# A four-layer sequence kernel on one core: the first batch's loads get a semaphore of their own, and DVE takes over GpSimd's low halves in the last attention body

## The chip, the cores and the metric

The kernel runs on 1 core of one Trainium2 chip. The metric is the device time of one execution in microseconds; lower is better. PE is TensorE, ACT is ScalarE, DVE is VectorE, POOL is GpSimd (it also issues indirect DMAs) and SP is SyncE, which here only issues DMAs.

## The reference

`x` has 8 batches of 512 rows of 128 numbers. Four sublayers follow, each closed by a layernorm of x plus its output:

```python
x = _layernorm(x + _L0_attn_ref(x, ...), axis=-1)   # windowed attention, 16 heads of 8
x = _layernorm(x + _L0_ffn_ref(x, ...), axis=-1)    # 16 experts, top 4, gelu
x = _layernorm(x + _L1_attn_ref(x, ...), axis=-1)   # linear attention with decay
x = _layernorm(x + _L1_ffn_ref(x, ...), axis=-1)    # 8 experts, top 2, silu
```

The attention is itself `residual + out` of a layernormed input with gamma and beta, and looks at 16 rows to each side. The router of the first expert layer is, for each row, `logits = -dist2(x, keys) + x @ rw.T + rb`; the kernel adds it as one product with `g_route = 2 * keys + rw` and one constant row `c_route = rb - |keys|^2`.

## The kernel before, in words

Every engine has its own hand-written instruction order, tied to the others by semaphores. The time falls into four stages: attention with routing (to about 305 us), the scatter of the last rows and the experts of the first layer (to about 600 us), the linear attention, and the experts of the second layer with the final sums. The change touches only the first of them and the scatter behind it.

**The start.** SP issues 13 loads on one queue (`LOADS`, line 441): the first batch's rows, the first constants, then small ones, `decay` and `log_alpha` last. All count on one semaphore `loaded`, and DVE, PE, ACT and POOL each wait for all 13. ACT issues four more loads (`loaded_act`). DVE zeroes `vf` (line 741), and then makes the routing constants (`keys2`, `g_route`, `c_route`, `fours`, `b2t`) before the first batch's statistics (`prep_stats(0)`, line 758) and its normalised rows (`prep_xhat(0)`). PE multiplies `keys2` (line 1422) and the two linear-attention weights (line 1423, whose result ACT scales into `wc`), and then transposes the first batch (`turn(0)`). ACT computes `dexp`, `alpha`, `dlog` and `wc`, and then `prep(0)`, which writes `xn_t`. Behind this PE projects (`project`), ACT and DVE split the results into a bf16 high and low half (`half`, `split_half`), PE spreads them into stacks which ACT and DVE copy out (`take_even`, `take_odd`), and PE makes the values (`values(0)`) and the first scores.

**The bodies.** `over_attention` runs one body for each batch, bodies 0 and 1 by hand, 2 to 5 in a loop, 6 and 7 by hand. A body has five windows `w`. In it DVE divides each window's result (`divide`, line 810), takes the maxima of scores (`max_of`, `split_max`, lines 790 to 800), and in window 0 also splits the next batch's projections (`split_half`) and computes the routing weights and slots of the batch before last (`weigh`, `place`, which ends by writing `sidx` and raising `slots_ready`). `nxt` says that there is a next batch; `prev == 2` that there are two before.

**What POOL does.** In windows 0 to 3 it makes the low half of one chunk of the expert weights (`w0_lo`, line 619; the high half is ACT's), in window 1 and 2 small reciprocal roots (`rstd_of_y`, `rstd_of`), in window 3 the low half of the previous batch's rows (`low_rows`, line 643). In windows 1 to 4 it also issues 16 indirect DMAs (`scatter`, line 636), each writing 128 rows of the batch before last to their experts' regions; each waits for `exp_done` of the running window's group (`paced_scatter`), the first also for `slots_ready` and for `x1_spread` (ACT's copies of the rows). After body 7 POOL scatters batch 6 and batch 7 with no pace, 16 DMAs each, with a root and `low_rows` of batch 7 between them. The experts begin once SP has seen every scatter land.

Of the kernel before, what the change touches and what calls it, by code (L numbers as in the profile page):

```python
# [22 lines left out]
P = 128  # L23
D = 128
# [93 lines left out]
def program(nc, x_in, w_all, wq_s, wk_s, wv_t, wo_t, gamma, beta, keys_t, rw_t, rb, b1, b2,  # L118
            w_write, w_read_t, decay, log_alpha, wr, const, const_b, out):
    ctx = ExitStack()  # L120
    with ctx:
# [8 lines left out]
        def sem(name):  # L130
# [187 lines left out]
        (loaded, loaded_act, loaded_later, hi_done, lo_done, pool_step, dve_step, routes_ready, init_done, var_ready, rstd_ready, gated, gated_high,  # L318
# [8 lines left out]
                "loaded loaded_act loaded_later hi_done lo_done pool_step dve_step routes_ready init_done var_ready rstd_ready gated gated_high "  # L327
# [94 lines left out]
        LOADS, LOADS_ACT, LOADS_LATER = 13, 4, 5  # L422
# [143 lines left out]
        def _(pool):  # L566
# [22 lines left out]
            pool.wait_ge(loaded_act, 16 * LOADS_ACT)  # L589
            for s in range(2):  # L590
                ins = pool.tensor_copy(w_once[:, s, :].rearrange("p (h d) -> p h d", d=HD),
                                       (wqs, wks)[s][:, :].rearrange("p (h x) -> p h x", x=4 * HD)[:, :, 0:HD])
            ins.then_inc(w_once_ready, 1)
            pool.wait_ge(loaded, 16 * LOADS)
# [118 lines left out]
            rstd_of(0)  # L713
            rstd_of(1)
# [24 lines left out]
        def _(dve):  # L739
            ch = Chain(dve, dve_step)  # L740
            dve.memset(vf[:, :, :, :, :], 0.0).then_inc(v_zero, 1)
            dve.wait_ge(loaded, 16 * LOADS)
            dve.wait_ge(init_done, 1)

            dve.tensor_tensor(keys2[:, :], keys_sb[:, 0, :], keys_sb[:, 0, :], ALU.mult).then_inc(keys_ready, 1)
            dve.scalar_tensor_tensor(out=g_route[:, :], in0=keys_sb[:, 0, :], scalar=2.0, in1=keys_sb[:, 1, :],
                                     op0=ALU.mult, op1=ALU.add)
            dve.wait_ge(routes_ready, 1)
            ch.link(dve.tensor_tensor(c_route[:, :], rb_sb[:, :], rt_lg[:, 0, :], ALU.subtract))
            dve.tensor_reduce(fours[:, :], ident[:, RING:P].rearrange("p (a b) -> p a b", b=RING)[:, :, 0], AX.X, ALU.add)  # L750
# [312 lines left out]
            def body(b, i, par, prev, nxt, nxt2):  # L1063
# [5 lines left out]
                for w in range(NW):  # L1069
# [59 lines left out]
            split_half(0, 1)  # L1129
            take_odd(0, 0, 1)  # L1130
# [5 lines left out]
            take_odd(0, 0, 7)  # L1136
            max_of(0, 0, 0)
# [728 lines left out]
```

## Time and profile before

| | us |
|---|---|
| median of 3 runs | 1002.17 |
| lowest, highest | 1000.47, 1005.12 |
| the profiled execution's own time | 1005.16 |
| its span, from first to last instruction | 1003.3 |
| mean granted TensorE clock over the span | 0.856 |
| PE, DVE, POOL, ACT busy | 737.3, 652.7, 548.0, 488.0 |

The profiled execution was as long as the slowest timed one. The busy times are over the whole span; no engine is busy throughout, so they say less than the rows of the stage in question. The granted clock is given as a share of 2.4 GHz; it has two levels, 1.0 and 0.5 (1.2 GHz), and a stretch between them holds some of both.

### The profile page before, as it was taken

How to read it: one execution, taken by the hardware profiler on the slowest of the kernel's cores; microseconds unless marked ns; L12 is line 12 of the kernel's file. 1: busy time of each engine (PE TensorE's matmuls, PEld its weight loads, DVE VectorE, ACT ScalarE, POOL GpSimd, SP SyncE). 2: the span in 40 equal slices, each digit the busy share in tenths (PEclk: the TensorE clock that was granted, in tenths of full speed). 3: DMA queues.
4: the chain of work that ended last, by engine and by line, in shares of the span. 5: the costliest groups of instructions: out<-in, count | busy, mean ns of one | idle time of the engine just before them, and what ended most of it. 6: DMA issues, size and time to landing. Idle time of an engine off the chain costs nothing.

```text
span 1003.3 us, 34835 instructions
## 1 busy us (share of the span) xinstructions
PE 737.3 (73%) x11638; PEld 601.2 (60%) x11639; DVE 652.7 (65%) x1988; ACT 488.0 (49%) x1174; POOL 548.0 (55%) x568
## 2 busy tenths in 40 slices
PE   2789889789987108999999991746664189999900
PEld 1466566566666107999899891634553179988900
DVE  4356667577756405777777775778775357777756
ACT  2355546456555105666666660223322257777713
POOL 1022176386568764677777772377767624445433
PEclk9799989899999558999999995776676589999965
DMA  7011121121222233343434433143332233222253
GB/s 219 2 45 35 29 73 53 39 82 50 65 68 76 69 111 81 77 87 80 89 84 87 90 66 127 51 131 100 108 104 73 86 63 67 63 53 55 51 162 99
DMA packets 135794, 78.97 MB, mean 79 GB/s; under 512 B 104338, under 2 KB 116793, under 8 KB 135696
## 3 DMA queue, kind: packets, MB, share of 16 engines
q1 hardware_dynamic: 121808, 50.97, 20.8%
q0 software_dynamic: 13312, 25.31, 8.0%
q8 instruction: 66, 1.08, 0.5%
q10 hardware_dynamic: 576, 1.34, 0.4%
q14 instruction: 32, 0.26, 0.1%
HBM read 32.34 MB, written 32.63 MB: 65 GB/s over the span
## 4 chain that ended last, share of the span: by engine, by line
PE 57%; DVE 13%; issue 12%; POOL 10%; ACT 3%; DMA 3%; SPq 1%; POOLq 0%; DVEq 0%; ACTq 0%
PE avbank L1676 7%; POOL xs L636 7%; PE proj L1676 7%; PE avbank L1527 4%; PE s L1655 3%; PE s L1656 3%; PE s L1657 3%; PE t L1656 3%; PE t L1655 3%; PE t L1657 3%; PE t L1721 3%; DVE nm L790 2%; PE t L1514 2%; PE proj L1433 2%; PE s L1477 2%
## 5 line engine op out<-in xcount | busy, mean ns | idle before, releaser
L702 POOL DMA_INDIRECT yt<-ysb,to_now x224 | 229.1, 1023 | 162.6 <-ACT ysb L1307 87.4
L636 POOL DMA_INDIRECT xs<-x1p,sidx x192 | 187.6, 977 | 55.2 <-issue 48.2
L930 DVE CAST h_hi<-act_out 128x512 bf16<-128x512 f32 x152 | 70.5, 464 | 77.3 <-ACT act_out L1320 74.2
L1655 PE MATMUL s<-xt,w_hi 128*128 128x256 bf16 x296 | 81.8, 276 | 42.5 <-DMA xt<-xs 42.5
L931 DVE TENSOR_TENSOR h_lo<-act_out,h_hi 128x512 bf16<-128x512 f32 x152 | 106.3, 699 | 5.2
L619 POOL TENSOR_TENSOR w_lo<-w_raw,w_hi 128x512 bf16<-128x512 f32 (+1 forms) x32 | 37.1, 1158 | 112.5 <-ACT w_hi L1291 112.2
L1221 ACT ACTIVATE prob<-t 128x384 f32<-128x384 f32 (+1 forms) x160 | 73.1, 510 | 35.8 <-PE t L1514 35.7
L1676 PE MATMUL avbank<-w_hi,h_hi 128*128 x448 | 81.1, 220 | 1.3 <-issue 0.8
L1657 PE MATMUL s<-xt,w_lo 128*128 128x256 bf16 x296 | 81.9, 277 | 0.0
L1656 PE MATMUL s<-xt,w_hi 128*128 128x256 bf16 x296 | 81.9, 277 | 0.0
L1655 PE MATMUL t<-xt,w_hi 128*128 128x256 bf16 x296 | 81.3, 275 | 0.0
L1656 PE MATMUL t<-xt,w_hi 128*128 128x256 bf16 x296 | 81.2, 274 | 0.0
L1657 PE MATMUL t<-xt,w_lo 128*128 128x256 bf16 x296 | 81.1, 274 | 0.0
L1676 PE MATMUL avbank<-w_hi,h_lo 128*128 x448 | 79.4, 219 | 0.0
L1676 PE MATMUL avbank<-w_lo,h_hi 128*128 x448 | 79.3, 219 | 0.0
L1676 PE MATMUL proj<-w_hi,h_hi 128*128 x448 | 78.3, 219 | 0.6 <-DVE h_lo L941 0.5
L1676 PE MATMUL proj<-w_hi,h_lo 128*128 x448 | 78.1, 219 | 0.0
L1676 PE MATMUL proj<-w_lo,h_hi 128*128 x448 | 78.1, 219 | 0.0
L1320 ACT ACTIVATE act_out<-s,b_sb 128x256 f32<-128x256 f32 x152 | 59.6, 474 | 15.9 <-PE s L1657 15.5
L1320 ACT ACTIVATE act_out<-t,b_sb 128x256 f32<-128x256 f32 x152 | 59.5, 475 | 12.9 <-PE t L1657 12.6
L1527 PE MATMUL avbank<-prob,vf 128*32 128x96 f32 (+1 forms) x1280 | 61.8, 267 | 3.0 <-DVE ao_t L811 1.7
L1527 PE MATMUL avbank<-prob,one_of 128*32 128x96 f32 (+1 forms) x1280 | 60.1, 262 | 1.1 <-issue 1.1
(230 smaller groups left out, 2025.1 us busy)
## 6 DMA issues: line engine op xcount, KB each, us to landing
w_raw<-w_all SPq DMA_DIRECT2D x56, 256.0 KB
gat<-yt SPq DMA_DIRECT2D x8, 1024.0 KB, 5.8
gat<-yt SPq DMA_DIRECT2D x8, 512.0 KB, 4.2
yt<-ysb,to_now POOLq DMA_INDIRECT x224
xs<-tail_rows SPq DMA_DIRECT2D x24, 129.0 KB, 2.6
xs<-x1p,sidx POOLq DMA_INDIRECT x192, 2.8
out<-ow SPq DMA_DIRECT2D x8, 256.0 KB, 2.3
xt<-xs SPq DMA_TRANSPOSE x112
```

Of the source, the lines that this page charges most:

```text
L619: pool.tensor_tensor(w0_lo[:, bass.ds(at, CH)], w_raw[:, w % 2, :], w0_hi[:, bass.ds(at, CH)], ALU.subtract).then_inc(lo_done, 1)
L636: pool.indirect_dma_start(out=xs[n][:, :], out_offset=bass.IndirectOffsetOnAxis(sidx[:, par, at:at + 1], 0), in_=x1p[:, par, t, k, :], in_ ...
L702: pool.indirect_dma_start(out=yt[n][:, :], out_offset=bass.IndirectOffsetOnAxis(to_now[:, u, s:s + 1], 0), in_=ysb[:, u, s, :], in_offset= ...
L930: ch.link(dve.tensor_copy(h_hi[:, par, c, :], act_out[:, par, c, :]))
L931: dve.tensor_tensor(h_lo[:, par, c, :], act_out[:, par, c, :], h_hi[:, par, c, :], ALU.subtract).then_inc(split_done[n], 1)
L1221: nc.scalar.activation(prob[:, g, 0:width], t_bank[g % 2][:, 0:width], ACT.Exp, scale=SCALE).then_inc(exp_done, 1)
L1320: ins = nc.scalar.activation(act_out[:, par, c, :], h_bank[2 * par + c // 2][:, (c % 2) * TILE:(c % 2 + 1) * TILE], ACT.Gelu, bias=b1_sb[: ...
L1527: ins = pe.matmul(dst[32 * t:32 * t + 32, 0:nq], value_block(par, w, t, g) if dst is num_ps else ones, prob[:, g, t * nq:(t + 1) * nq], st ...
L1655: pe.matmul(dst, w_h, xt[:, u, 0, :], start=True, stop=False)
L1656: pe.matmul(dst, w_h, xt[:, u, 1, :], start=False, stop=False)
L1657: return pe.matmul(dst, w_l, xt[:, u, 0, :], start=False, stop=True)
L1676: ins = pe.matmul(dst, x[:, par, c, rows], w, start=(n == 1 and c == 0 and m == 0 and k == 0), stop=True, skip_group_check=True)
```

## The change

Semaphore `loaded` is cut into `loaded_x` (first batch's rows, first constants, gamma and beta, which now come first in SP's queue) and `loaded` (the other nine); `loaded_act` into `loaded_w` (the weights that `w_once` is made from) and the rest. The routing constants are made later on every engine. Only half of `vf` is zeroed at the start; the other half follows `split_half(0, 1)`. In the bodies, `split_half(b + 1, 1)` moves behind `weigh` and `place`. In body 7, and behind it, POOL makes no low halves: DVE makes four of weights (`low_weights`) and two of rows (`low_rows`).

```diff
-        LOADS, LOADS_ACT, LOADS_LATER = 13, 4, 5
+        LOADS_X, LOADS, LOADS_W, LOADS_ACT, LOADS_LATER = 4, 9, 2, 2, 5
...
# POOL
-            pool.wait_ge(loaded_act, 16 * LOADS_ACT)
-            for s in range(2):
...
+            pool.wait_ge(loaded_x, 16 * LOADS_X)
+            def weights_once():
+                pool.wait_ge(loaded_w, 16 * LOADS_W)
...
-                        if (w, g) == (3, 0) and prev:
+                        if (w, g) == (3, 0) and prev and nxt:
                             low_rows(0, b - 1, 1 - par)
...
-                    if w < CPB_0:
+                    if w < CPB_0 and nxt:
...
             rstd_of(0)
+            weights_once()
             rstd_of(1)
...
-            scatter(0, 0, 1, range(K0 // 2))
-            low_rows(0, B - 1, 1)
-            scatter(0, 0, 1, range(K0 // 2, K0))
+            scatter(0, 0, 1, range(K0))
# DVE
-            dve.memset(vf[:, :, :, :, :], 0.0).then_inc(v_zero, 1)
-            dve.wait_ge(loaded, 16 * LOADS)
+            dve.memset(vf[:, 0, :, :, :], 0.0).then_inc(v_zero, 1)
+            dve.wait_ge(loaded_x, 16 * LOADS_X)
...
+            def low_weights(c, k):
+                dve.wait_ge(hi_done, c + 1)
+                dve.wait_ge(lo_done, c)
+                apart(dve)
+                dve.tensor_tensor(w0_lo[:, c * CH:(c + 1) * CH], w_raw[:, k, :], w0_hi[:, c * CH:(c + 1) * CH],
+                                  ALU.subtract).then_inc(lo_done, 1)
+            def low_rows(b, par):
+                dve.wait_ge(x1_high, b + 1)
+                dve.tensor_tensor(x1p[:, par, :, 0, D:2 * D], x1f[:, :, :], x1p[:, par, :, 0, 0:D],
+                                  ALU.subtract).then_inc(x1_low, 1)
...
                         if nxt:
                             split_half(b + 1, 0)
-                            split_half(b + 1, 1)
                         if prev == 2:
                             weigh(0, b - 2)
                             place(0, b - 2, par)
+                        if nxt:
+                            split_half(b + 1, 1)
+                    if not nxt and w > 0:
+                        low_weights(b * CPB_0 + w - 1, (w - 1) % 2)
...
+                        if not nxt:
+                            low_rows(b - 1, 1 - par)
...
             split_half(0, 1)
+            dve.memset(vf[:, 1, :, :, :], 0.0).then_inc(v_zero, 1)
             take_odd(0, 0, 1)
...
             take_odd(0, 0, 7)
+            routes()
...
             normalise(B - 1, B // 2 - 1, 1)
+            low_rows(B - 1, 1)
             take_logits(0, B - 1)
# ACT: exp and ln of decay, and wc, go from before prep(0) to behind values(0, 0)
+            act.wait_ge(v_zero, 2)
+            values(0, 0)
+            act.wait_ge(loaded, 16 * LOADS)
# PE
             values(0)
+            routes()
```

ACT at its start, before the change; the row's number is a line, `[waits ...]` the semaphores ahead of the instruction:

```order
L1377 ACT_TABLE_LOAD [waits v_zero]
L1377 ACTIVATE dexp<-dec 128x1 [waits loaded]
L1378 ACTIVATE alpha<-dec 128x1
L1380 ACT_TABLE_LOAD
L1380 ACTIVATE dlog<-dexp 128x1 [waits gamma_ready]
L1382 ACTIVATE wc<-avbank,alpha 128x128 [waits wc_ready]
L1193 ACTIVATE xn_t<-proj,gb 128x512 [waits xhat_turned,init_done]
```

and of the change:

```order
L1221 ACT_TABLE_LOAD [waits xhat_turned]
L1221 ACTIVATE xn_t<-proj,gb 128x512 [waits loaded_x]
L1226 CAST qk_half<-proj 128x512 [waits proj_ready] x2
L1230 CAST qst<-proj 128x512 [waits built,init_done]
L1230 CAST qst<-proj 128x512 [waits built]
L1230 CAST kst<-proj 128x512 [waits built] x2
```

The number of table loads stays the same, but the first one now stands between PE's transposes (`xhat_turned`) and `xn_t`. DVE in window 0 of body 6, before and then of the change (`sidx` is the end of `place`, `rden` the start of the next `divide`):

```order
L780 TENSOR_TENSOR qk_half<-proj,qk_half 128x512 x2
L856 TENSOR_REDUCE msum<-mask 128x16
...
L871 CAST carry_b<-carry 128x16
L872 TENSOR_TENSOR pr<-oneh,r 128x256
...
L875 CAST sidx<-slf 128x16
L810 RECIPROCAL rden<-avbank 128x112
```

```order
L785 TENSOR_TENSOR qk_half<-proj,qk_half 128x512
L861 TENSOR_REDUCE msum<-mask 128x16
...
L876 CAST carry_b<-carry 128x16
L877 TENSOR_TENSOR pr<-oneh,r 128x256
...
L880 CAST sidx<-slf 128x16
L785 TENSOR_TENSOR qk_half<-proj,qk_half 128x512
L815 RECIPROCAL rden<-avbank 128x112
```

The second split has moved from ahead of `weigh` and `place` to behind them. POOL in body 7 and behind it, before and then of the change:

```order
L636 DMA xs<-x1p,sidx 69632x258 x4
L619 TENSOR_TENSOR w_lo<-w_raw,w_hi 128x512
L636 DMA xs<-x1p,sidx 69632x258 x4
L630 TENSOR_TENSOR rstd<-ve,cf 128x4
L619 TENSOR_TENSOR w_lo<-w_raw,w_hi 128x512
L636 DMA xs<-x1p,sidx 69632x258 x4
L619 TENSOR_TENSOR w_lo<-w_raw,w_hi 128x512
L636 DMA xs<-x1p,sidx 69632x258
L643 TENSOR_TENSOR x1p<-x1f,x1p 128x4x128
L636 DMA xs<-x1p,sidx 69632x258 x3
L619 TENSOR_TENSOR w_lo<-w_raw,w_hi 128x512
L636 DMA xs<-x1p,sidx 69632x258 x8
```

```order
L639 DMA xs<-x1p,sidx 69632x258 x8
L633 TENSOR_TENSOR rstd<-ve,cf 128x4
L639 DMA xs<-x1p,sidx 69632x258 x16
L633 TENSOR_TENSOR rstd<-ve,cf 128x4
L639 DMA xs<-x1p,sidx 69632x258 x28
```

The four `w_lo` and the `x1p` are gone from POOL's row of DMAs (the first 4 of the 8 belong to body 6), and so is a second `x1p` behind the last `rstd` (the 28 DMAs at the end stood as 2 and 26 around it); the DMAs themselves are the same.

## Rows read from the trace of the kernel before

**Rows 1.** the chain that ended last, by line, 303 to 375 us
```profile
by line: POOL xs L636 51.2%; issue 27.2%; POOL w_lo L619 4.0%; DMA xs<-x1p,sidx 3.3%; POOL x1p L643 3.2%; ACT x1p L1234 2.4%; ACT prob L1221 2.3%; POOL rstd L630 1.8%; DVE nm L790 1.8%; ACT w_hi L1291 0.7%; ACT mov L1216 0.4%; PE xbank L149
```

**Rows 2.** the start in order of time: start us, us taken, engine, line, operation
```profile
1.86 4.33 DVE L741 MEMSET vf<- 128x5120 f32 x1 [1.86 <-issue]
...
2.25 0.43 SPq L441 DMA_DIRECT2D keys_sb<-rw_t  x1
...
6.63 0.43 SPq L441 DMA_DIRECT2D dec<-log_alpha  x1
...
10.48 0.18 DVE L745 TENSOR_TENSOR keys<-keys_sb 128x16 f32<-128x16 f32 x1 [4.29 <-DMA dec<-log_alpha]
...
10.76 0.58 PE L1422 MATMUL xbank<-keys,ones_f 128*128 128x16 f32 x2 [10.76 <-DVE keys L745]
10.79 1.28 ACT L1380 ACT_TABLE_LOAD   x1
...
11.18 0.77 PE L1423 MATMUL avbank<-ww_sb 128*128 128x128 f32 x2
...
12.09 0.20 ACT L1380 ACTIVATE dlog<-dexp 128x1 f32<-128x1 f32 x1
...
12.49 0.87 DVE L758 BATCH_NORM_STATS2 stat<-xres 128x6 f32<-128x128 f32 x4
...
22.90 0.69 DVE L780 TENSOR_TENSOR qk_half<-proj,qk_half 128x512 bf16<-128x512 f32 x1 [1.01 <-ACT qk_half L1198]
...
24.82 0.69 DVE L785 CAST qst<-proj 128x512 bf16<-128x512 f32 x1 [1.22 <-PE proj L1444]
```

**Rows 3.** DMA issues of the start; last number, us from issue to landing
```profile
keys_sb<-rw_t SPq DMA_DIRECT2D x1, 8.0 KB, 5.9
...
dec<-log_alpha SPq DMA_DIRECT2D x1, 0.5 KB, 3.8
```

**Rows 4.** PE in window 1 of bodies 5 and 6, in order of time
```profile
233.29 0.37 PE L1527 MATMUL avbank<-prob,one_of 128*32 128x112 f32 x8
...
237.79 0.27 PE L1492 MATMUL xbank<-cb,nmx 128*16 128x48 bf16 x4 [0.54 <-DVE nmx L800]
...
272.48 0.27 PE L1492 MATMUL xbank<-cb,nmx 128*16 128x48 bf16 x4 [0.31 <-DVE nmx L800]
```

**Rows 5.** DVE in window 0 of body 5
```profile
232.26 0.25 DVE L856 TENSOR_REDUCE msum<-mask 128x16 f32<-128x64 bf16 x1
...
234.47 0.86 DVE L810 RECIPROCAL rden<-avbank 128x112 f32<-128x112 f32 x1
```

**Rows 6.** ACT in window 1 of the last body
```profile
301.93 0.84 ACT L1221 ACTIVATE prob<-t 128x384 f32<-128x384 f32 x2
```

**Rows 7.** POOL in the last body and behind it
```profile
302.10 1.15 POOL L619 TENSOR_TENSOR w_lo<-w_raw,w_hi 128x512 bf16<-128x512 f32 x1 [6.26 <-ACT w_hi L1291]
303.41 0.98 POOL L636 DMA_INDIRECT xs<-x1p,sidx  x1 [0.16 <-issue]
...
314.47 0.96 POOL L636 DMA_INDIRECT xs<-x1p,sidx  x1 [0.30 <-issue]
...
316.80 0.99 POOL L636 DMA_INDIRECT xs<-x1p,sidx  x1 [0.17 <-issue]
...
329.07 0.96 POOL L636 DMA_INDIRECT xs<-x1p,sidx  x1 [0.30 <-issue]
...
354.85 0.97 POOL L636 DMA_INDIRECT xs<-x1p,sidx  x1 [2.43 <-issue]
...
372.55 0.96 POOL L636 DMA_INDIRECT xs<-x1p,sidx  x1 [0.30 <-issue]
```

**Rows 8.** DVE, the last batch's slots
```profile
345.29 0.17 DVE L875 CAST sidx<-slf 128x16 uint32<-128x16 f32 x1
```

**Rows 9.** windows of bodies 2 and 5: length, busy of each engine, PE clock, DMA share
```profile
119.90:157.00 37.10, 33.06 (x823) 23.44 (x819) 24.53 (x84) 20.77 (x50) 23.76 (x23) 0.91 0.20 60
...
233.60:268.40 34.80, 30.86 (x823) 22.04 (x819) 24.59 (x84) 20.70 (x50) 23.45 (x23) 1.00 0.21 64
```

More of the change, by code:

```diff
@@ L326, in program @@
             sem(n) for n in (
-                "loaded loaded_act loaded_later hi_done lo_done pool_step dve_step routes_ready init_done var_ready rstd_ready gated gated_high "
+                "loaded_x loaded loaded_w loaded_act loaded_later hi_done lo_done pool_step dve_step routes_ready init_done var_ready rstd_ready gated gated_high "
                 "xhat_ready xhat_turned xn_ready proj_ready half_ready halves_split built stack_even stack_odd spread_ready w_once_ready v_ready v_copied "
@@ L433, in _ @@
             for dst, src in [(xres[:, 0:T, :], x_tiles[:, 0:T, :]), (cf[:, 0:C_NMAT], const[:, 0:C_NMAT]),
-                             (keys_sb[:, 0, :], keys_t), (keys_sb[:, 1, :], rw_t), (gb[:, 0:1], gamma),
-                             (gb[:, 1:2], beta), (rb_sb[:, :], rb.to_broadcast([P, E0])),
+                             (gb[:, 0:1], gamma), (gb[:, 1:2], beta)]:
+                sp.dma_start(dst, src).then_inc(loaded_x, 16)
+            for dst, src in [(keys_sb[:, 0, :], keys_t), (keys_sb[:, 1, :], rw_t), (rb_sb[:, :], rb.to_broadcast([P, E0])),
                              (ww_sb[:, 0, :], w_write), (ww_sb[:, 1, :], w_read_t),
@@ L588, in _ @@
             pool.memset(one_of[:, :].rearrange("p (g x) -> p g x", g=G)[:, :, 0:HD], 1.0).then_inc(init_done, 1)
-            pool.wait_ge(loaded_act, 16 * LOADS_ACT)
-            for s in range(2):
[L591 to L594, printed above, removed]
+            pool.wait_ge(loaded_x, 16 * LOADS_X)
+            def weights_once():
+                pool.wait_ge(loaded_w, 16 * LOADS_W)
+                for s in range(2):
+                    ins = pool.tensor_copy(w_once[:, s, :].rearrange("p (h d) -> p h d", d=HD),
+                                           (wqs, wks)[s][:, :].rearrange("p (h x) -> p h x", x=4 * HD)[:, :, 0:HD])
+                ins.then_inc(w_once_ready, 1)
             def rstd_of(b):
@@ L1186, in _ @@
         def _(act):
-            for dst, src in [(wqs[:, :], wq_s), (wks[:, :], wk_s), (cb[:, :], const_b), (wv[:, :], wv_t)]:
+            for dst, src in [(wqs[:, :], wq_s), (wks[:, :], wk_s)]:
+                act.dma_start(dst, src).then_inc(loaded_w, 16)
+            for dst, src in [(wv[:, :], wv_t), (cb[:, :], const_b)]:
                 act.dma_start(dst, src).then_inc(loaded_act, 16)
-            act.wait_ge(loaded, 16 * LOADS)
+            act.wait_ge(loaded_x, 16 * LOADS_X)
             def prep(b):
@@ L1373, in linear_body @@
                 high_weights(2)
-            act.wait_ge(v_zero, 1)
+            prep(0)
+            for s in range(2):
+                half(0, s)
+            act.wait_ge(init_done, 1)
+            for j in range(0, 2 * G, 2):
+                take_even(0, 0, j)
+            act.wait_ge(v_zero, 2)
+            values(0, 0)
+            act.wait_ge(loaded, 16 * LOADS)
             nc.scalar.activation(dexp[:, :], dec[:, 0:1], ACT.Exp, scale=-1.0).then_inc(gamma_ready, 1)
@@ L1382, in _ @@
             nc.scalar.activation(wc[:, :], avbank[:, 0:D], ACT.Identity, scale=alpha[:, 0:1])
-            act.wait_ge(init_done, 1)
-            prep(0)
-            for s in range(2):
-                half(0, s)
-            for j in range(0, 2 * G, 2):
-                take_even(0, 0, j)
-            values(0, 0)
             act.wait_ge(masks_in, 16 * MASKS)
@@ L1417, in _, with routes @@
         def _(pe):
-            pe.wait_ge(loaded, 16 * LOADS)
-            pe.wait_ge(keys_ready, 1)
-            pe.wait_ge(init_done, 1)
-            pe.matmul(rt_lg[:, 0, :], ones_f[:, :], keys2[:, :], start=True, stop=True).then_inc(routes_ready, 1)
-            pe.matmul(avbank[:, 0:D], ww_sb[:, 0, :], ww_sb[:, 1, :], start=True, stop=True).then_inc(wc_ready, 1)
+            pe.wait_ge(loaded_x, 16 * LOADS_X)
+            def routes():
+                pe.wait_ge(loaded, 16 * LOADS)
+                pe.wait_ge(keys_ready, 1)
+                pe.wait_ge(init_done, 1)
+                pe.matmul(rt_lg[:, 0, :], ones_f[:, :], keys2[:, :], start=True, stop=True).then_inc(routes_ready, 1)
+                pe.matmul(avbank[:, 0:D], ww_sb[:, 0, :], ww_sb[:, 1, :], start=True, stop=True).then_inc(wc_ready, 1)
             def turn(b):
@@ L1760, in _ @@
                 stacks(0, j, j + 1)
+            pe.wait_ge(loaded_act, 16 * LOADS_ACT)
             values(0)
+            routes()
             pe.wait_ge(masks_in, 16 * MASKS)
```

25 lines of the change are left out of this document (13 added, 12 removed).

## The prediction

> **What bounds the kernel now.** I read the page first: no engine is busy throughout, so everything hangs on which wait ends last in each stage. The change lies ahead of the first experts, so I followed the chain that ended last up to there, and laid the timelines of the engines beside it.
>
> At the start the chain runs along SP's issues to the landing of the thirteenth small load [rows 2, 3]: `log_alpha` is issued at 6.63 and lands 3.8 later, at 10.43, and DVE starts `keys2` at 10.48. It then does routing constants until 12.49, when the first statistics begin. From there to the first scores it is a relay of PE, ACT and DVE, each waiting for the one before.
>
> In the bodies the relay goes on, mostly on PE. One link is DVE's: in window 0 PE ends its weighted sums at 233.29 + 0.37 = 233.66 [rows 4], but DVE takes them up only at 234.47 [rows 5], since it is still in `weigh` and `place` (232.26 to 234.47, 2.21 us), which stand behind the second split and so behind ACT's late half. PE feels it one window later: at `turn_max` (line 1492) it sits idle 0.54 for DVE's `nmx` in body 5 and 0.31 in body 6 [rows 4].
>
> From the last body on it is POOL. Of the stretch from 303 to 375 us the chain puts 51.2% on its scatters, 27.2% on the gaps between them ("issue"), 4.0% on `w_lo` and 3.2% on `low_rows` [rows 1]. Scatters with nothing between them start (372.55 - 354.85) / 14 = 1.264 apart (the first and last of 15) [rows 7]. The same pair of scatters with a `w_lo` between starts 316.80 - 314.47 = 2.33 apart [rows 7]; that gap holds just one `w_lo`, so each low half costs POOL 2.33 - 1.26 = 1.07. The slots of the last batch are written at 345.29 + 0.17 = 345.46 [rows 8], whereas POOL comes to need the second of that batch's scatters at 354.85 - 2.43 = 352.42 [rows 7]: POOL's queue is the bound, not the routing.
>
> **The start, step by step.** (1) The four loads of `loaded_x` are the first four in the queue. The fourth today, `rw_t`, lands at 2.25 + 5.9 = 8.15 [rows 2, 3]. The wait ends at 8.15 and not at 10.43: 2.28 gained. Bounds: nothing, if small loads land only when the queue runs dry; 10.43 - (2.25 + 3.8) = 4.38, if gamma and beta take only as long as `log_alpha`. I take the middle, since it is the same place in the same queue. (2) The routing constants leave DVE's path: 12.49 - 10.48 = 2.01 gained [rows 2]. (3) ACT's first table load now stands behind `xhat_turned`, ahead of `xn_t`, and nothing covers it. The one at 10.79 held ACT until 12.09 [rows 2]: 1.30 lost. (4) The second half of the `memset` comes behind the second split, which ends at 22.90 + 0.69 = 23.59. Half of 4.33 is 2.17, so DVE is free at 25.7, overlapped by 0.1, where `take_odd` starts at 24.82 [rows 2]: 0.8 lost. (5) PE makes the two routing products between the values and the first scores. They took 10.76 to 11.18 + 0.77 = 11.95 [rows 2], 1.19, of which I take 1.0 behind a running PE; between nothing (if hidden) and 1.19. `w_once` on POOL now follows the first root but still ends before `xn_t`; ACT's exponentials lie in its wait for the first maxima. Sum: 2.28 + 2.01 - 1.30 - 0.8 - 1.0 = 1.2 gained, from -1.1 to 4.3 with the ends of (1) and (5).
>
> Of (3), the Trainium skill (ScalarE: Activation LUTs, section What ACT_TABLE_LOAD costs) says that a switch costs the load and a drain, some 2.66 us together. The trace has 1.28 for the load and the next activation 0.02 behind it [rows 2], so no drain shows. By the page the start would gain 1.36 less and come out about even.
>
> **The bodies.** With `weigh` and `place` ahead of the second split they fill DVE's wait for ACT. Then `place` ends some 0.7 earlier, the second split follows (0.69, the kind of [rows 2]) and ends at about 233.1, before PE's sums at 233.66; `project_out`, which waits for that split, starts only behind the sums. So `rden` starts at 233.7 instead of 234.47, 0.75 earlier, and PE's idle 0.54 and 0.31 vanish. Above the idle time PE bounds itself, so no more comes. `prev == 2` and `nxt` hold in bodies 2 to 6: 4 x 0.54 + 0.31 = 2.5 gained, if bodies 2 to 4 are like 5. Bounds: nothing (ACT or POOL next in line) and 5 x 0.75 = 3.8.
>
> **The last body and the tail.** POOL today begins with `w_lo` at 302.10 and its first scatter at 303.41 [rows 7]. Without `w_lo` that scatter waits for the exponential of its group: two end at 301.93 + 0.84 = 302.77, the first at about 302.4 [rows 6], and the scatter starts at 302.6: 0.8 gained. Then three `w_lo` and one `low_rows` fall out of a POOL that never waits: 4 x 1.07 = 4.3. The root in window 1 needs DVE's statistics, now behind one `low_weights`: POOL waits perhaps 0.1. Behind the body one more `low_rows` falls out: 1.07. Sum: 0.8 + 4.3 - 0.1 + 1.1 = 6.1.
>
> DVE takes on six operations of 0.69 each (nearest row: the split of [rows 2], same shape and type), 4.1 in all. The first delays the maxima in window 1, and so the attention of this body, by about 0.7; the others lie in DVE's waits. What hides them is POOL's queue: the scatters of batch 6 begin at 329.07 - 5.0 = 324.1 [rows 7], and in the timeline, moved by these steps, its slots are ready some 3 before. Those of batch 7 move with POOL's last root, 5.0 earlier, to 340.5 [rows 8], and are needed near 346. If that cover were gone, the price would be one operation, 0.7. SP's tails and the experts start from the slots and the last scatter and shift with them. The refill of `w_raw` now waits for DVE's low half, some 1.6 later for the third chunk of the body; ACT takes that chunk 5 later, long enough for 256 KB.
>
> **Sum.** 1.2 + 2.5 + 6.1 = 9.8. The profiled execution took 1005.16, so its like would take 995.4. The median of the runs shown, 1002.17, stands 3.0 below it; I take 9.8 from the median: 992.4, rounded to 992.5.
>
> **Rivals.** *A, the scatters don't close up.* If DVE's low halves hold POOL while it makes descriptors, 4.1 of the tail's gain comes back: 9.8 - 4.1 = 5.7, at 996.5. Against it: a scatter lasts 0.96 at 314.47 amid DVE's work and 0.96 at 372.55 with DVE idle [rows 7]. The Trainium skill (SBUF — State Buffer, section Who interferes with whom) has DVE operations with two SBUF inputs contend with GpSimd's reads only, and infers that descriptors are spared; these rows agree so far, but none has a `low_weights` in it. *B, start and bodies give nothing:* the wait of `loaded_x` ends late or PE takes the DVE slack back through ACT: 6.1 alone, 996.1. For it: the relay is tight, and the sum of the start has three losses against two gains. *C, the change doesn't do what it says:* the last gate is not POOL but the landing of DMAs and the tails, so the tail gives half, and the start and the bodies nothing: 3.1, 999.1. Against it: the gaps of 0.30 are steady. *D, slower: PE's clock falls more often.* Body 2 took 37.10 at clock 0.91, body 5 took 34.80 at 1.00 for the same work [rows 9]: one stretch at 1.2 GHz costs 2.3. The moves alter where PE idles. To end at 1007.5, over 0.5% slower, 9.8 + 5.3 = 15.1 must be lost, 6.6 such stretches more; it takes 5 to eat the gain. Against it: the change shortens PE's idle times in the bodies, and a low clock while POOL scatters costs nothing.
>
> **How the numbers follow.** Forecast, 0.64; A 0.08; B 0.16; C 0.07; D 0.02, and 0.03 for what I don't see. Half a per cent, 5 us, is about what a measurement of this kernel can tell from no change. The forecast's own range is 989 to 995.5: the bounds of start and bodies, taken together by half, and 1.5 for the clock and the median. To leave no more than 2 in 10 out I go up to 998, over A and B. Faster by over 0.5% (below 997.2): the forecast and nearly all of A and B, 0.86. Within 0.5%: C and the rest of B, 0.10. Slower: 0.04.
>
> **What would show it.** First statistics at 8.2 instead of 12.49; a table load of 1.28 between PE's transposes and `xn_t`; first scores 1.2 earlier. No PE wait over 0.1 at line 1523 in window 1 of bodies 2 to 6. In body 7 POOL's scatters 1.26 apart, broken by one root, and the last one 9.8 earlier than 372.55, at 362.8. The prediction is wrong if `loaded_x` lands after 9.5, if POOL shows waits for ACT's exponentials or slots behind window 1 of body 7, if the pause of 2.43 grows, or if PE's clock is at 0.5 in stretches of the bodies where it is now at 1.

## The result, and the profile after

| | before | changed |
|---|---|---|
| median, us | 1002.79 | 999.14 |
| range, us | 999.18 to 1005.12 | 995.04 to 1002.97 |
| ratio | 1 | 0.9965, 95% interval 0.9954 to 0.9977 |
| span of the profiled execution, us | 1003.3 | 998.3 |

The change gained 3.5 (2.3 to 4.6), where 9.8 were forecast; its time of 999.14 lies above the upper edge of the forecast range, 998. Three terms made the sum: 1.2 at the start, 2.5 in the bodies, 6.1 in the last body and the tail. They are read in that order.

**The start.** The timeline of the changed kernel (start us, us taken, engine, line, operation), to be laid beside [rows 2]:

```profile
2.24 0.43 SPq L435 DMA_DIRECT2D gb<-beta  x1
...
9.30 0.87 DVE L763 BATCH_NORM_STATS2 stat<-xres 128x6 f32<-128x128 f32 x4 [5.78 <-DMA gb<-beta]
...
14.49 1.28 ACT L1221 ACT_TABLE_LOAD   x1 [14.36 <-PE proj L1459]
15.79 0.78 ACT L1221 ACTIVATE xn_t<-proj,gb 128x512 f32<-128x512 f32 x1
...
21.61 0.60 PE L1475 MATMUL proj<-qk_half,spread_of 32*128 32x512 bf16 x4 [1.49 <-DVE qk_half L785]
21.94 2.19 DVE L1153 MEMSET vf<- 128x2560 f32 x1 [0.48 <-issue]
...
24.05 0.63 DVE L790 CAST qst<-proj 128x512 bf16<-128x512 f32 x1
...
33.68 1.06 PE L1500 MATMUL s<-mask_s,cb 128*128 128x512 bf16 x2
...
35.53 1.29 DVE L795 TENSOR_REDUCE nm<-s 128x8 f32<-128x512 f32 x2 [1.97 <-PE s L1508]
```

The DMA issues of the same kernel, last number us from issue to landing:

```profile
gb<-beta SPq DMA_DIRECT2D x1, 0.5 KB, 7.0
```

The first statistics start 3.19 earlier than before (12.49 to 9.30), not 4.3 as forecast: beta, the last load of `loaded_x`, lands at 2.24 + 7.0 = 9.24. ACT's table load (14.49) stands on the path as forecast, 1.28 with `xn_t` 0.02 behind it; 1.85 is left (`xn_t` started at 17.64 before). The second half of the memset keeps DVE from `take_odd` until 24.05, although PE ended the stacks near 22.2; 0.77 is left of 24.82. The routing products on PE (at 32.83 and 33.11) use up the rest: the first scores' mask product starts at 33.68, before at 33.60, and the first maxima at 35.53, before at 35.38. The start has gained nothing and lost 0.15.

**The bodies.** Each window begins for DVE with `rden`. Below, the length of window 2, say, is the time from the `rden` of window 1 to the `rden` of window 2. In body 4 PE's clock was granted in full in both profiles, so the two can be compared. Before (windows 0 to 4 of body 4, and window 0 of body 5):

```profile
199.70 0.86 DVE L810 RECIPROCAL rden<-avbank 128x112 f32<-128x112 f32 x1
...
205.31 0.76 DVE L810 RECIPROCAL rden<-avbank 128x96 f32<-128x96 f32 x1 [0.23 <-PE avbank L1527]
...
211.10 0.76 DVE L810 RECIPROCAL rden<-avbank 128x96 f32<-128x96 f32 x1 [0.36 <-PE avbank L1527]
...
217.20 0.76 DVE L810 RECIPROCAL rden<-avbank 128x96 f32<-128x96 f32 x1 [3.55 <-PE avbank L1527]
...
226.72 0.84 DVE L810 RECIPROCAL rden<-avbank 128x112 f32<-128x112 f32 x1
...
234.47 0.86 DVE L810 RECIPROCAL rden<-avbank 128x112 f32<-128x112 f32 x1
```

Changed:

```profile
197.93 0.86 DVE L815 RECIPROCAL rden<-avbank 128x112 f32<-128x112 f32 x1 [0.63 <-PE avbank L1558]
...
203.54 0.76 DVE L815 RECIPROCAL rden<-avbank 128x96 f32<-128x96 f32 x1 [0.24 <-PE avbank L1558]
...
209.68 0.76 DVE L815 RECIPROCAL rden<-avbank 128x96 f32<-128x96 f32 x1 [0.35 <-PE avbank L1558]
...
216.28 0.76 DVE L815 RECIPROCAL rden<-avbank 128x96 f32<-128x96 f32 x1 [4.04 <-PE avbank L1558]
...
225.82 0.85 DVE L815 RECIPROCAL rden<-avbank 128x112 f32<-128x112 f32 x1
...
232.84 0.86 DVE L815 RECIPROCAL rden<-avbank 128x112 f32<-128x112 f32 x1 [0.63 <-PE avbank L1558]
```

The move works in its place: window 0 takes 7.02 instead of 7.75, and PE takes up `nmx` in window 1 of body 5 without the 0.54 of [rows 4] (nor does it wait there in bodies 2, 3, 4 and 6):

```profile
236.17 0.26 PE L1523 MATMUL xbank<-cb,nmx 128*16 128x48 bf16 x4
```

But windows 2 and 3 take more: 6.14 instead of 5.79 and 6.60 instead of 6.10. The whole body takes 34.91 instead of 34.77. Where it goes, changed kernel, body 4:

```profile
205.85 1.15 POOL L622 TENSOR_TENSOR w_lo<-w_raw,w_hi 128x512 f32 x1
...
206.49 0.55 DVE L769 TENSOR_SCALAR ve<-mv 128x4 f32<-128x4 f32 x1
...
207.77 0.59 PE L1475 MATMUL proj<-qk_half,spread_of 32*128 32x512 bf16 x3 [0.94 <-DVE kst L790]
...
214.22 1.20 PE L1508 MATMUL s<-kst,qst 32*32 32x64 bf16 x64
```

`ve` takes 0.55 and ends at 207.04, when POOL's `w_lo` (205.85 + 1.15 = 207.00) ends. Before, it took 0.17, behind that `w_lo`, which ended at 206.85 + 1.15 = 208.00:

```profile
206.85 1.15 POOL L619 TENSOR_TENSOR w_lo<-w_raw,w_hi 128x512 f32 x1
...
208.25 0.17 DVE L764 TENSOR_SCALAR ve<-mv 128x4 f32<-128x4 f32 x1
```

The cast to `kst` behind `ve` comes later for it, and PE sits idle 0.94 for that cast at 207.77, where it had been 0.59. In window 3 the 64 small score products take 1.20 instead of 0.71, with pauses for which the trace names no semaphore.

**The last body and the tail.** POOL and DVE in the changed kernel, against [rows 7]:

```profile
302.08 0.96 POOL L639 DMA_INDIRECT xs<-x1p,sidx  x1 [5.86 <-ACT prob L1249]
...
303.09 0.68 DVE L1062 TENSOR_TENSOR w_lo<-w_raw,w_hi 128x512 bf16<-128x512 f32 x1
303.35 1.25 POOL L639 DMA_INDIRECT xs<-x1p,sidx  x1 [0.30 <-ACT prob L1249]
...
308.39 1.33 POOL L639 DMA_INDIRECT xs<-x1p,sidx  x1 [0.19 <-issue]
...
328.87 1.04 POOL L633 TENSOR_TENSOR rstd<-ve,cf 128x4 f32<-128x4 f32 x1
...
348.44 0.97 POOL L639 DMA_INDIRECT xs<-x1p,sidx  x1 [2.06 <-issue]
...
366.14 0.96 POOL L639 DMA_INDIRECT xs<-x1p,sidx  x1 [0.31 <-issue]
```

The first scatter stands at 302.08, the last at 366.14 instead of 372.55: 6.41 earlier. But 1.10 of it was there when the last body began (`rden` of its window 0: 300.81, before 301.91). The tail's own part is 5.3, against a term of 6.1. POOL remains the gate: the experts' first gather on POOL starts 14.89 behind the last scatter (381.03), before 14.78 (387.33). Slots of batch 7 come at 340.23 (before 345.29) and are early as forecast: the pause ahead of the last fifteen scatters is 2.06, before 2.43.

### The profile page after: what moved, and what is told of

Its sections match the earlier page's. It is cut to its first block, busy times and chain, and to the rows that moved or that the text cites. A ratio compares the mean times of both kernels' runs of the same rounds, so it can differ in the third digit from the quotient of the medians.

```text
span 998.3 us, 34845 instructions
## 1 busy us (share of the span) xinstructions
PE 733.8 (74%) x11638; PEld 599.3 (60%) x11639; DVE 654.9 (66%) x1995; ACT 488.2 (49%) x1174; POOL 545.2 (55%) x562
## 4 chain that ended last, share of the span: by engine, by line
PE 62%; DVE 11%; POOL 9%; issue 8%; ACT 5%; DMA 3%; SPq 0%; POOLq 0%; DVEq 0%; ACTq 0%
PE avbank L1707 8%; PE proj L1707 7%; POOL xs L639 7%; PE avbank L1558 5%; PE s L1686 3%; PE s L1687 3%; PE s L1688 3%; PE t L1686 3%; PE t L1687 3%; PE t L1688 3%; PE t L1752 3%; PE t L1545 2%; PE s L1508 2%; PE proj L1464 2%; DVE nm L795 2%
## 5 line engine op out<-in xcount | busy, mean ns | idle before, releaser
L705 POOL DMA_INDIRECT yt<-ysb,to_now x224 | 231.7, 1035 | 160.5 <-ACT ysb L1335 87.4
L622 POOL TENSOR_TENSOR w_lo<-w_raw,w_hi 128x512 f32 (+1 forms) x28 | 32.5, 1160 | 106.8 <-ACT w_hi L1319 106.6
L815 DVE RECIPROCAL rden<-avbank 128x96 f32<-128x96 f32 (+1 forms) x40 | 31.8, 796 | 45.4 <-PE avbank L1558 45.4
```

Source lines behind the costliest of these rows:

```text
L622: pool.tensor_tensor(w0_lo[:, bass.ds(at, CH)], w_raw[:, w % 2, :], w0_hi[:, bass.ds(at, CH)], ALU.subtract).then_inc(lo_done, 1)
L705: pool.indirect_dma_start(out=yt[n][:, :], out_offset=bass.IndirectOffsetOnAxis(to_now[:, u, s:s + 1], 0), in_=ysb[:, u, s, :], in_offset= ...
```

## The experiments

Ratios are to the kernel before, timed on the same chip in each group.

| kernel | median | ratio | 95% interval |
|---|---|---|---|
| tail_only | 999.54 | 0.9959 | 0.9942 to 0.9976 |
| start_only | 1002.68 | 1.0000 | 0.9983 to 1.0016 |
| split_only | 1003.52 | 1.0004 | 0.9988 to 1.0019 |
| start_fixed | 994.57 | 0.9914 | 0.9893 to 0.9935 |
| no_lo | 1009.89 | 1.0071 | 1.0042 to 1.0100 |
| no_lo_split | 1004.22 | 1.0011 | 0.9993 to 1.0029 |
| best | 994.33 | 0.9920 | 0.9891 to 0.9950 |
| lo_early | 1005.66 | 1.0019 | 1.0002 to 1.0036 |
| best_lo_early | 994.67 | 0.9915 | 0.9896 to 0.9934 |
| table_memset | 995.47 | one run | |
| gb_first | 999.16 | one run | |

**tail_only.** The kernel before with the last body and the tail of the change:

```diff
-                        if (w, g) == (3, 0) and prev:
+                        if (w, g) == (3, 0) and prev and nxt:
                             low_rows(0, b - 1, 1 - par)
-                    if w < CPB_0:
+                    if w < CPB_0 and nxt:
...
+                    if not nxt and w > 0:
+                        low_weights(b * CPB_0 + w - 1, (w - 1) % 2)
```

> The kernel before with the last body and the tail of the change alone: in body 7 and behind it DVE makes the low halves and low rows, POOL makes none. My theory now: this part is the only one that pays. In the changed kernel the last scatter of batch 7 came 6.41 earlier, of which 1.1 was there already when body 7 began, so it expects the last scatter 5.3 earlier than 372.55 (at about 367.3) and the kernel about 5 faster, ratio 0.995. Rival (the tail's gain is partly lost behind the last scatter, in the experts): the scatter as early, but the kernel only 2 to 3.5 faster. The prediction on record has 6.1 for this part.

The start of the last body and the last scatter:

```profile
298.22 0.86 DVE L808 RECIPROCAL rden<-avbank 128x112 f32<-128x112 f32 x1 [0.79 <-PE avbank L1543]
...
363.90 0.96 POOL L636 DMA_INDIRECT xs<-x1p,sidx  x1 [0.30 <-issue]
```

From the last body's `rden` to the last scatter it takes 363.90 - 298.22 = 65.7, before 372.55 - 301.91 = 70.6: 5.0 gained, and the kernel is 4.1 faster (2.4 to 5.8). So this part pays alone; the interval doesn't tell the 5 of my theory from the 2 to 3.5 of the rival. The scatter as a whole stands 8.65 earlier than before, more than expected; 3.7 of that is from ahead of the last body, where this kernel has the old code, and goes with a higher granted clock of PE there (below). Behind the scatter some 3.5 of the 8.65 is lost again: from its start to the end of the span this profile takes 634.3 at clock 0.83, the one before 630.75 at 0.84, with equal code. The loss is not at the start of the experts, whose first gather comes 14.66 behind the scatter, before 14.78.

**start_only.** The start of the change alone, without the split and the tail.

> The kernel before with the start of the change alone (the semaphore of its own for the rows, the late routing constants, the memset in two halves). My theory now: the two gains (the statistics start at about 9.3 instead of 12.49) are eaten by the table load (1.3), the second memset (1.8, since PE runs the stacks faster behind a busier stretch), the routing products (1.1), and a gap on POOL: the first maxima of the scores start at 35.4 to 35.6 against 35.38 before, and the kernel is within 1 of before. Rival (the start did pay, and only the disturbance of the bodies hid it): first maxima over 1 earlier, kernel over 1 faster. The prediction on record has 1.2 for this part.

First statistics at 9.10, first maxima at 35.40 (before 35.38), ratio 1.0000. The start is worth nothing, as the rows above say.

**split_only.**

```diff
                             split_half(b + 1, 0)
-                            split_half(b + 1, 1)
                         if prev == 2:
                             weigh(0, b - 2)
                             place(0, b - 2, par)
+                        if nxt:
+                            split_half(b + 1, 1)
```

> The kernel before with one thing changed: in window 0 the second split of q and k stands behind weigh and place on DVE. My theory now: window 0 gets 0.7 to 1.1 shorter in bodies 2 to 6, but windows 2 and 3 get longer by 0.3 and 0.5, since there a POOL operation holds DVE and PE pauses in the scores; by the start of body 7 it nets 0 to 0.5, the kernel within 1 of before. Rival (the disturbance comes from the start's other phase, not from the split): windows 2 and 3 as before, body 7 starts 2 to 3 earlier and the kernel is 2.5 faster, as the prediction on record had it.

Window 0 of body 5 takes 7.02, window 2 takes 6.12 and window 3 takes 6.58: the pattern of the changed kernel, with the start of the kernel before. start_only and tail_only have 5.80 and 6.11 there. So what windows 2 and 3 give back comes with the split, not with the start, and it leaves nothing of the forecast 2.5: ratio 1.0004 (0.9988 to 1.0019), where 2.5 would be 0.9975. The three parts together make 0.0 + 0.4 - 4.1 = -3.7; the whole change has -3.5.

**start_fixed.** The changed kernel with four repairs at the start:

```diff
-        LOADS_X, LOADS, LOADS_W, LOADS_ACT, LOADS_LATER = 4, 9, 2, 2, 5
+        LOADS_X, LOADS, LOADS_W, LOADS_ACT, LOADS_LATER = 2, 9, 4, 2, 5
+            for dst, src in [(gb[:, 0:1], gamma), (gb[:, 1:2], beta)]:
+                sp.dma_start(dst, src).then_inc(loaded_w, 16)
...
             dve.memset(vf[:, 0, :, :, :], 0.0).then_inc(v_zero, 1)
+            dve.memset(vf[:, 1, :, :, :], 0.0).then_inc(v_zero, 1)
...
+            act.wait_ge(v_zero, 1)
+            nc.scalar.activation(alpha[:, :], vf[:, 0, 0, 0, 0:1], ACT.Identity)
+            act.wait_ge(loaded_w, 16 * LOADS_W)
```

Besides, `routes()` stands behind `spread_of` on DVE and behind `project` on PE, `c_route` behind the second split, and the `Ln` of `dlog` behind the attention.

> The changed kernel with its start mended: the first statistics wait for the rows and constants alone (two loads; gamma and beta count on the semaphore of the weights), ACT loads its table early with an activation of one zero column, the whole memset stands at the start, DVE's routing constants and PE's two products stand in their waits before the stacks, the logarithm comes behind the attention. My theory now: every loss of the start is gone, 3.3 (statistics) + 1.3 (table) + 1.8 + 0.5 (memset) + 1.1 (products) = up to 8.0; first maxima at 28 instead of 35.53, and the kernel 6 to 8 faster than the changed one, at about 992. Rival (the masks or a later load are the real gate of the first scores): first maxima at 31 or later with a wait for a DMA, kernel 2 to 4 faster.

```profile
2.63 1.28 ACT L1222 ACT_TABLE_LOAD   x1 [2.50 <-issue]
...
6.11 0.81 DVE L767 BATCH_NORM_STATS2 stat<-xres 128x6 f32<-128x128 f32 x4
...
11.28 0.78 ACT L1227 ACTIVATE xn_t<-proj,gb 128x512 f32<-128x512 f32 x1 [7.16 <-PE proj L1465]
...
28.74 1.29 DVE L799 TENSOR_REDUCE nm<-s 128x8 f32<-128x512 f32 x2 [4.05 <-PE s L1514]
```

Statistics at 6.11, the table loaded at 2.63, `xn_t` at 11.28 without a load ahead of it, `take_odd` right behind its stacks (18.12), no products ahead of the masks. First maxima at 28.74, 6.8 earlier than in the changed kernel and no DMA in the way; the kernel is 0.5% faster than the changed one (0.9914 against 0.9965, 5.1 us), less than the 6 to 8 expected. Some 1.7 of the 6.8 does not arrive. This kernel's profile has PE's clock at 0.94 through bodies 0 to 6 and takes 251.40 there, the changed one 0.97 and 248.66; whether that is the reason one profile each can't show.

**table_memset.** The changed kernel with two of these repairs, the early table and the memset in one piece.

> The changed kernel with ACT's table loaded early (an activation of one zero column behind the first memset) and the second half of the memset directly behind the first; one look. If my reading of the start is right, xn_t follows PE's transposes by 0.1 instead of 1.3, take_odd(1) is no longer behind the memset, and the first maxima come 1.28 + 1.8 to 2.3 earlier than 35.53, at 32 to 32.5. Rival (another wait takes their place): less than 2 earlier.

```profile
14.30 0.78 ACT L1223 ACTIVATE xn_t<-proj,gb 128x512 f32<-128x512 f32 x1 [10.17 <-PE proj L1461]
...
32.61 1.29 DVE L796 TENSOR_REDUCE nm<-s 128x8 f32<-128x512 f32 x2 [1.98 <-PE s L1510]
```

`xn_t` is 1.49 earlier than at 15.79 (0.2 of it was there at the statistics), `take_odd` (21.06) 2.99, the first maxima 2.92. So the two cost 2.7 together at the first maxima, where the forecast had 1.30 + 0.8 = 2.1.

**gb_first.** The changed kernel, with gamma and beta issued ahead of the rows and the constants.

> The changed kernel with the four loads of loaded_x issued in another order: gamma and beta first, then the rows and the constants; one look. My theory (the gate at 9.27 was the landing of beta's 128 elements of 4 bytes behind the large loads, 7.0 from issue, not the place as fourth in the queue): issued at 0.73 and 1.2 they land by 6 to 7, the rows and constants near 6.5 to 7, and the first statistics start at 6.5 to 7.5 instead of 9.30. Rival (the fourth load of the queue lands at 8 to 9 whatever it is): no earlier than 8.5.

The DMA issues:

```profile
gb<-beta SPq DMA_DIRECT2D x1, 0.5 KB, 3.4
```

and the first statistics of the same kernel:

```profile
7.25 0.87 DVE L763 BATCH_NORM_STATS2 stat<-xres 128x6 f32<-128x128 f32 x4 [3.73 <-DMA cf<-const]
```

Issued first, gamma and beta land in 3.3 and 3.4 instead of 5.7 and 7.0; the fourth load is now `cf`, and the wait ends at 7.25 instead of 9.30. So it was not the place as fourth that held the gate, but gamma and beta behind the large loads. The first maxima stand at 33.35, 2.2 earlier than in the changed kernel. The one time of this kernel, 999.16, shows none of it, which one run can't refute: its body stretch ran at a clock of 0.95 and took 250.46 (48.75 to 299.21), the changed kernel's 248.66 at 0.97.

**no_lo and no_lo_split.** The kernel before, in the old and the new order of the splits, without GpSimd's low halves in bodies 0 to 6:

```diff
                     if w < CPB_0:
                         pool.wait_ge(hi_done, CPB_0 * b + w + 1)
                         at = (b * CPB_0 + w) * CH
-                        pool.tensor_tensor(w0_lo[:, bass.ds(at, CH)], w_raw[:, w % 2, :],
-                                           w0_hi[:, bass.ds(at, CH)], ALU.subtract).then_inc(lo_done, 1)
+                        if nxt:
+                            pool.sem_inc(lo_done, 1)
+                        else:
+                            pool.tensor_tensor(w0_lo[:, bass.ds(at, CH)], w_raw[:, w % 2, :],
+                                               w0_hi[:, bass.ds(at, CH)], ALU.subtract).then_inc(lo_done, 1)
...
+            pool.memset(w0_lo[:, 0:(B - 1) * CPB_0 * CH], 0.0).then_inc(init_done, 1)
```

> The kernel before without GpSimd's low halves of the weights in bodies 0 to 6 (w0_lo stays zero there from one memset at the start, POOL only counts on; the last body keeps its four). Leaves out a part of the computation: the low halves of the first experts' weights but for the last body's chunks. It is the base for the next kernel, with the old order of the splits. My theory (w_lo holds DVE where they meet): DVE's ve in window 2 takes 0.17, the x1f and xh groups 1.1, and the bodies are up to 0.5 each shorter than before. Rival (w_lo holds nobody): windows 0 to 4 of the bodies as before, within 0.1.

> The kernel without GpSimd's low halves in bodies 0 to 6, as the one before it in this list (the same part is left out), with the second split behind weigh and place. My theory (the split's gain is given back because POOL's w_lo now falls on DVE's ve and on the cast behind it in window 2): window 0 is 0.7 shorter as in the split alone, window 2 stays at 5.80 instead of 6.13, and 0.3 to 0.7 per body are kept, so the kernel is 1.5 to 3 faster than no_lo; the 0.45 in window 3, a pause of PE inside the scores that no semaphore explains, may stay. Rival (the give-back is PE's or ACT's alone): window 2 gets 0.33 and window 3 0.45 longer here too, and the two kernels are within 0.5 of each other.

Body 2 of no_lo, from `rden` to `rden` (columns: length, busy time of PE, PE's weight loads, DVE, ACT, POOL, PE's granted clock, DMA share, GB/s):

```profile
130.74:165.32 34.58, 30.54 (x821) 21.77 (x820) 24.54 (x84) 20.69 (x50) 19.06 (x19) 1.00 0.22 65
```

The same body of no_lo_split, same columns:

```profile
128.80:162.71 33.91, 30.54 (x820) 21.80 (x821) 24.59 (x84) 20.73 (x51) 19.14 (x19) 1.00 0.22 66
```

At full clock the split saves 34.58 - 33.91 = 0.67 in this body once POOL's `w_lo` is gone, against -0.14 (body 4) with it in the changed kernel. Bodies 4 and 5 of no_lo_split, also at full clock, take 34.18 and 34.19, which is 0.4 less than the same row of no_lo. The kernels differ by 5.7 in their medians (their intervals don't overlap), more than the 1.5 to 3 expected: 0.4 to 0.67 in five bodies is 2.0 to 3.4, and the rest stays open; in the two profiles PE's clock is 0.95 and 0.98 through bodies 0 to 6. In window 2 of body 4, and in the scores of window 3:

```profile
210.68 0.17 DVE L769 TENSOR_SCALAR ve<-mv 128x4 f32<-128x4 f32 x1
...
218.07 1.17 PE L1483 MATMUL s<-kst,qst 32*32 32x64 bf16 x64
```

`ve` is back at 0.17 and window 2 takes 5.89. The scores keep their pause in bodies 3, 4 and 5 (1.18, 1.17, 1.19), where no_lo has 0.68; window 3 takes 6.50, 6.48 and 6.51 there. In body 2 there is no pause (0.68), and window 3 takes 6.13. So the pause comes without `w_lo` too, but not in every body. Nor is it the split's alone: without the split, the scores in window 3 of body 2 take 0.90 to 0.95 in five kernels, before among them, and 0.68 to 0.73 in bodies 3 to 5. Both kernels reach body 0 late (first `rden` at 61.02 and 61.67, before 52.63) by their memset, which I had not priced (see the last section). So their ratios can be compared with each other, but not with those of the other kernels.

**best.** The mended start and the tail, the splits in the old order.

> The mended start and the last body and tail of the change, with the splits in their old order. My theory (the split is worth nothing): within 1 of start_fixed, at 994 to 995, ratio 0.991 to the kernel before; windows 0, 2 and 3 of the bodies at 7.75, 5.80 and 6.11 again. Rival (the split does pay, beside the mended start): 1.5 to 2.5 slower than start_fixed.

994.33 against 994.57: no difference with or without the split shows (ratios 0.9920 and 0.9914, each known to 2 or 3 us), and windows 0, 2 and 3 are back at 7.74, 5.80 and 6.10. Both are 0.8% faster than the kernel before and 0.5% than the changed one.

**lo_early and best_lo_early.** The split alone, and start_fixed, with POOL's `w_lo` of window 1 ahead of the fourth scatter:

```diff
+                        if (w, g) == (1, 2):
+                            low(b, w, nxt)
                         if (w, g) == (2, 1) and nxt2:
                             rstd_of(b + 2)
...
+                    if w != 1:
+                        low(b, w, nxt)
```

> The split alone, with one thing more: in window 1 of every body POOL makes its w_lo behind the third scatter instead of behind the fourth and the root. Nothing is left out. My theory (the split's gain is lost in window 2 because w_lo of window 1 falls on DVE's ve): w_lo starts 2.3 earlier in the window and ends before DVE comes to ve, so window 2 is 5.8 instead of 6.13 and window 0 stays at 7.02; 0.3 a body come back, the kernel is 1 to 2 faster than the split alone, 1002 or less. Rival (POOL's queue as a whole has become the bound): the wait only moves to another DVE operation of windows 1 or 2, and the kernel is within 0.5 of the split alone.

> The changed kernel with the mended start (as start_fixed), the splits in the new order, and in window 1 POOL's w_lo behind the third scatter. Nothing is left out. My theory: 1 to 2 faster than start_fixed, at 992.5 to 993.5, since window 2 goes from 6.13 to 5.8 in bodies 2 to 6. Rival (as for lo_early): within 0.5 of start_fixed.

In window 1 of body 5 of lo_early:

```profile
234.94 1.17 POOL L605 TENSOR_TENSOR w_lo<-w_raw,w_hi 128x512 f32 x1
...
237.88 0.17 DVE L770 TENSOR_SCALAR ve<-mv 128x4 f32<-128x4 f32 x1
```

`w_lo` ends at 236.11, `ve` takes 0.17, window 2 takes 5.80 (bodies 2 to 5 all between 5.79 and 5.80). Body 4 at full clock:

```profile
194.77:229.32 34.55, 30.52 (x820) 21.87 (x821) 25.47 (x83) 20.72 (x51) 23.58 (x23) 1.00 0.22 64
```

34.55, against 34.77 before and 34.91 in the changed kernel. So the place of the collision is right, and moving `w_lo` removes it; but against the kernel before that is 0.2 a body, and the timed kernels show none of it: 1.0019 and 0.9915, where split_only and start_fixed have 1.0004 and 0.9914. My expectation of 1 to 2 failed. Here the scores take 0.68 in bodies 2, 3 and 4, with the split in place, and window 3 of bodies 3 and 4 still takes 6.31 and 6.39 where start_only has 6.11: the pause is not all that window 3 gives back.

## Why the prediction was wrong

**The start, 1.2 forecast, none measured.** Step (1) failed: "The wait ends at 8.15 and not at 10.43: 2.28 gained." It ended at 9.24, and 1.18 was gained. I had taken `rw_t`'s 5.9 for the fourth place in the queue; beta, 128 elements of 4 bytes, took 7.0 there, and 3.4 when issued ahead of the large loads (gb_first). The trace before had already shown it landing late, at 8.55 (issued at 3.25, 5.3 to landing). Step (4) had the memset at 0.8; it cost 1.36 (2.13 ahead at the stacks, 0.77 behind it): PE was done with the stacks in 0.60 where the row before had 1.04, and DVE began the memset only 0.48 after the split. (2) was right at 2.01 and (3) nearly, 1.25 for 1.30; the products of (5) took 0.85 (0.77 ahead at the values behind `take_odd`, 0.08 behind at the mask product), for 1.0. Sum by the rows: 3.19 - 1.25 - 1.36 - 0.85, with 0.12 of small shifts: -0.15. start_only times it at 0.0. Of the table load the Trainium skill (ScalarE: Activation LUTs, section What ACT_TABLE_LOAD costs) had load and drain at 2.66 together; the changed kernel shows 1.28 and then 0.02, so no drain shows here either.

**The bodies, 2.5 forecast, none measured.** The mechanism ran as told up to its last sentence: `rden` 0.73 earlier, PE's 0.54 gone. The step that failed is "Above the idle time PE bounds itself, so no more comes": it counts what is gained at one wait and takes the other waits as fixed. But POOL's queue in the body hangs on ACT's first `w_hi`, which did not move, so `w_lo` of window 1 came 0.7 later against DVE and met `ve` (0.35 in window 2; shown by no_lo_split and lo_early, where it is gone). And window 3 gets 0.5 longer, mostly by PE's pause in the scores. In bodies 3 to 5 it was seen only with the split, also without `w_lo`, but not in every one; why is open, since the trace names no releaser. With both, 0.73 becomes nothing. Rival B had this much right ("start and bodies give nothing", 0.16), but its 996.1 is still 3.0 too low.

**The tail, 6.1 forecast, 5.3 by the rows and 4.1 timed.** The mechanism was right, the term too large. By its parts: first scatter 0.23 for 0.8. ACT's two exponentials end as I read them from [rows 6], 0.50 and 0.86 behind the window's `rden`, but the scatter, at 1.50 behind it before, starts at 1.27 and not at the 0.7 that I took; what holds it behind the exponentials is open. First scatter to the second root: 3.65 for 4.2. From there to the last: 1.43 for 1.1, as the pause shrank too. The 0.55 in the middle is rival A in small. Of the 20 scatters there three take 1.25, 1.33 and 1.10 instead of 0.96; what all 20 take above 0.96 comes to 0.80, before to 0.20. Those three are the ones that started while one of DVE's low halves was running (last section), which is A's mechanism; A's price of 4.1 did not come, because the other low halves began when a scatter had already started, and held nothing.

**Around the sum.** The median of before rose from 1002.17 to 1002.79 with more runs, which is 0.6 of the miss in the predicted time, none in the gain. Rival C's 999.1 is the measured time by luck: POOL's last scatter stayed the gate, and the tail gave 4.1 to 5.3, not half of 6.1. Two bounds were summed wrongly, without effect on the range, which goes to 998 anyway: the start's lower one is -1.3, not -1.1, and half of what start and bodies could fall short, with 1.5 added, gives 996.4, not 995.5. In the profiles the last scatter stands 6.41 earlier (5.31 by the tail, 1.10 from ahead of it), but the span is only 5.0 shorter: behind the scatter the changed kernel takes 632.16 and the one before 630.75, with equal code, at clocks of 0.83 and 0.84. Stretches of low clock lie in other places in each profile. From the first `rden` of body 0 to that of body 7, before:

```profile
52.63:301.91 249.28, 218.05 (x5701) 155.59 (x5698) 162.85 (x525) 139.25 (x330) 128.79 (x125) 0.95 0.19 54
```

changed, the same stretch:

```profile
52.15:300.81 248.66, 215.95 (x5701) 153.87 (x5698) 164.09 (x525) 139.20 (x330) 129.38 (x125) 0.97 0.18 54
```

tail_only, which has the code of before there:

```profile
51.91:298.22 246.31, 212.86 (x5701) 151.14 (x5698) 161.48 (x525) 139.20 (x330) 128.67 (x125) 0.98 0.18 55
```

Equal code takes 249.28 at a mean clock of 0.95 and 246.31 at 0.98. One profile therefore can't price a change in this stretch as a whole; only bodies at clock 1.00 and the timed ratios can. Rival D, the clock as a loss, was not needed for the result; that it takes part in start_fixed, at 0.94, is not excluded.

## What to carry to other kernels

A gain at one wait is not a gain of the loop until the engines that did not move have been followed round once: ask which other queue keeps its old time, and what now meets it. A start is a sum of small terms of both signs. So let the first work wait only for the loads that it really needs, and move whatever hid behind the old wait (a table load, a memset) to where there is still idle time. Time the parts alone: here one of three paid, and mending another was worth more than the whole change.

## What the hardware showed that was not expected

**A GpSimd operation held DVE until it ended.** POOL's memset in no_lo, and DVE's `xh` beside it:

```profile
28.07 12.04 POOL L718 MEMSET w_lo<- 128x14336 bf16 x1
...
29.45 11.31 DVE L778 TENSOR_SCALAR xh<-xres,mv,rstd 128x128 f32<-128x128 f32 x4
```

The group of four takes 11.31 instead of 1.11. Its first operation alone takes 10.74 and ends at 40.19, when the memset ends (40.11), though it reads one tile and its row constants. The cast from PSUM that started just before it, at 28.84, took its usual 0.69. The Trainium skill (SBUF — State Buffer, section Who interferes with whom) has `tensor_scalar` in its two-port mode and GpSimd exclude each other for a whole instruction, whoever comes first: the rows of `ve` and `xh` agree, and by it the forecast should have asked of every moved DVE operation what GpSimd does at that time.

**And DVE held GpSimd's scatters, if it came first.** The same section infers that GpSimd's making of descriptors is spared by DVE operations with two SBUF inputs. The traces here differ. In best, DVE's `w_lo` and the scatter that starts 0.04 behind it:

```profile
299.46 0.68 DVE L1066 TENSOR_TENSOR w_lo<-w_raw,w_hi 128x512 bf16<-128x512 f32 x1
299.50 1.54 POOL L640 DMA_INDIRECT xs<-x1p,sidx  x1 [0.19 <-issue]
```

All scatters that overlap one of DVE's low halves (`w_lo` or the rows' `x1p`, two SBUF inputs, 0.68 to 0.72), in the profiles of the seven kernels that have them on DVE:

| the scatter starts | scatters | it takes, us |
|---|---|---|
| before the DVE operation | 20 | 0.95 to 0.96, twice 1.03 |
| with 0.06 of the operation left | 1 | 0.95 |
| with 0.16 to 0.19 left | 7 | 1.00 to 1.09 |
| with 0.26 left | 1 | 1.10 |
| with 0.41 to 0.45 left | 9 | 1.25 to 1.33 |
| with 0.58 to 0.64 left | 5 | 1.42 to 1.54 |

So the scatter takes longer by about what is left of the DVE operation, less some 0.1, and hardly longer when it was there first. That is rival A's mechanism, at up to 0.6 for each scatter that it meets. Some of these scatters also run beside DVE's next operation; its share was not separated.
